# One expert tile instead of two kept in SBUF for the final sum, with a reordered second product, gather and normalisation

**Profiler page.** How to read it: one execution, slowest core, us unless ns; L and a number is a source line. 1 busy time by engine, 2 the same in 40 slices (tenths; PEclk the granted TensorE clock), 3 DMA queues, 4 the chain that set the end, 5 groups by cost and what they waited for, 6 DMA issues and landing times.

```text
span 171.0 us, 3710 instructions
## 1 busy us (share of the span) xinstructions
PE 161.0 (94%) x1266; PEld 136.2 (80%) x1266; DVE 94.0 (55%) x316; ACT 85.9 (50%) x261; POOL 82.3 (48%) x194
## 2 busy tenths in 40 slices
PE   7989999999999899999889999999999999999970
PEld 5657777544888697779879999999999999999960
DVE  1013999998998982689270244322324564410883
ACT  0272555867553376772726347555555555554000
POOL 1299450975004203306775877777778752220031
PEclk9999999999999999996999999999999999999998
DMA  5999999999940000001221900000000100004303
GB/s 164 358 336 419 420 410 414 415 400 377 319 152 0 0 0 4 2 2 45 73 70 49 280 13 25 25 24 23 27 22 29 48 23 27 23 27 119 117 0 108
DMA packets 14248, 23.05 MB, mean 135 GB/s; under 512 B 1847, under 2 KB 11284, under 8 KB 14102
## 3 DMA queue, kind: packets, MB, share of 16 engines
q1 hardware_dynamic: 11856, 19.15, 31.3%
q0 software_dynamic: 1184, 2.28, 3.9%
q10 hardware_dynamic: 1190, 1.38, 2.4%
HBM read 17.56 MB, written 5.25 MB: 133 GB/s over the span
## 4 chain that ended last, share of the span: by engine, by line
PE 79%; DMA 6%; POOL 4%; DVE 3%; ACT 3%; issue 1%; SPq 1%; DVEq 0%; POOLq 0%
PE ps L1381 21%; PE ps L1394 19%; PE ps L1154 10%; DMA arena<-in_x 6%; PE ps L1234 5%; POOL base L460 3%; PE ps L1306 3%; PE ps L1350 3%; PE ps L1341 2%; PE ps L1291 2%; PE ps L1292 2%; PE ps L1366 2%; PE ps L1432 2%; PE ps L1202 1%; PE ps L1205 1%
## 5 line engine op out<-in xcount | busy, mean ns | idle before, releaser
L807 DVE SCALAR_TENSOR_TENSOR conv<-conv,vecs 128x240 f32<-128x240 f32 (+1 forms) x94 | 34.2, 427 | 5.8 <-ACT conv L578 5.3
L1381 PE MATMUL ps<-conv 64*128 64x128 f32 x576 | 36.4, 278 | 1.0 <-issue 0.5
L1381 PEld LDWEIGHTS ps<-conv 64*128 64x128 f32 x576 | 33.5, 188 | 4.5 <-issue 3.6
L1394 PE MATMUL ps<-w_s,conv 128*128 x192 | 34.1, 328 | 0.0
L1394 PEld LDWEIGHTS ps<-w_s,conv 128*128 128x128 f32 x192 | 30.8, 190 | 0.5 <-issue 0.2
L712 ACT ACTIVATE conv<-ps,conv 128x128 f32<-128x128 f32 x96 | 26.6, 375 | 8.8 <-PE ps L1381 8.5
L506 POOL DMA_INDIRECT slot_results<-arena,home x14 | 15.9, 1133 | 16.1 <-DVE arena L1090 12.0
L1090 DVE COPY arena<-ps 128x192 f32<-128x192 f32 x14 | 5.0, 358 | 30.8 <-PE ps L1394 30.8
L703 ACT COPY conv<-ps 128x256 f32<-128x256 f32 x16 | 6.0, 372 | 26.0 <-PE ps L1367 20.6
L1154 PE MATMUL ps<-arena 128*128 128x288 f32 x72 | 18.0, 408 | 0.6 <-DMA arena<-in_x 0.6
L1154 PEld LDWEIGHTS ps<-arena 128*128 128x128 f32 x72 | 13.5, 190 | 4.9 <-DMA arena<-in_x 0.8
(11 more groups left out here) (271 smaller groups left out, 271.2 us busy)
## 6 DMA issues: line engine op xcount, KB each, us to landing
w_s<-in_w SPq DMA_DIRECT2D x8, 579.0 KB, 16.8
w_s<-in_w SPq DMA_DIRECT2D x8, 576.0 KB, 17.4
arena<-in_x SPq DMA_DIRECT2D x4, 432.0 KB, 9.7
slot_rows<-zero SPq DMA_DIRECT2D x1, 1568.0 KB
pw_s<-in_pw SPq DMA_DIRECT2D x1, 1152.0 KB, 10.7
slot_results<-zero SPq DMA_DIRECT2D x1, 864.0 KB
arena<-slot_rows SPq DMA_DIRECT2D x1, 784.0 KB, 5.2
diag_s<-slot_results SPq DMA_DIRECT2D x4, 192.0 KB, 3.2
```

Source lines behind the costliest of these rows:

```text
L807: ins = nc.vector.scalar_tensor_tensor(out=o, in0=a, scalar=w, in1=o, op0=ALU.mult, op1=ALU.add)
L1381: last = mm(p1_ps[i % 2][h][:, c * P:(c + 1) * P], w1_cur[r, i % 2, (3 * c + k) * P:(3 * c + k + 1) * P], xs[r, i % 2, k * P:(k + 1) * P], ...
L1394: last = mm(y_ps[i % 2], hT[:, i % 2, k * P:(k + 1) * P], w2_flat[:, bass.ds(expert * (FK * D) + k * D, D)], start=(k == 0), stop=(k == FK ...
```

**Starting point.**

| what | value |
|---|---|
| time, median of 3 runs | 170.91 us (170.65 to 171.29) |
| the profiled execution's own time | 172.82 us |
| its span in the profile | 171.0 us |
| TensorE (PE) busy | 161.0 us, 94% |
| VectorE (DVE) busy | 94.0 us, 55% |
| ScalarE (ACT) busy | 85.9 us, 50% |
| GpSimd (POOL) busy | 82.3 us, 48% |
| chain that ended last, PE share | 79% |
| second products (L1394), all 16 tiles | 34.1 us |
| indirect stores of results (L506), 14 | 15.9 us |
| mean granted TensorE clock | 0.985 |

**Reference program.**

```python
h = _layernorm(h + attn(h))
# the ffn of h:
v = clip(x @ v_w + v_b, -3, 3)
G = bk_green_diag((-2.0 + v) - 1j)              # recursion along the 37 tokens
comb = top-2 of softmax(x @ gate_w + gate_b), normalised
hid = gelu(einsum('bnd,edf->bnef', x, w1) + b1)  # 8 experts, 192 -> 768
y = einsum('bnef,efd->bned', hid, w2) + b2       # 768 -> 192
ffn = einsum('bne,bned->bnd', comb, y) + bk_scale * (clip(feats(G)) @ out_w + out_b)
out = _layernorm(h + ffn)
```

**Change tried.** OWN goes from 2 to 1, so tile 14 is stored and loaded like the others, and only tile 15 is added from SBUF. The gather of its weights moves to the turn of tile 13 in GpSimd's loop. In the final sum TensorE now does all spectral products, then all products of the kept tile, each ahead of the loaded rows, instead of in turn by token tile. The first normalisation goes ahead of the statistics of token tile 3, the others behind all statistics. Tile 0's second product goes ahead of tile 1's first product; for this the transposed weights (`combt_ps`) move from PSUM banks 5 and 6 to 2 and 3, and the wait for their copy moves to the first product of tile 1. A small product that zeroes a PSUM region moves behind the centred rows.

```diff
-OWN = 2
+OWN = 1
...
-        combt_ps = psf[0:SPEC, 5 * 512:5 * 512 + NT * P]
+        combt_ps = psf[0:SPEC, 2 * 512:2 * 512 + NT * P]
...
-                elif done == SEQ + 8:
+                elif i >= S - 2 * OWN - 1 and i < S - OWN - 1:
+                    k = i - (S - 2 * OWN - 1)
                     pool.wait_ge(d_wd, 16)
                     pool.wait_ge(own_idx_rdy, 1)
-                    for k in range(OWN):
-                        nc.gpsimd.indirect_dma_start(
+                    nc.gpsimd.indirect_dma_start(
...
             for k, tiles in enumerate(last_groups):
                 for t in tiles:
+                    if t == 3:
+                        last_norm(0)
...
-                if k:
-                    last_norm(k - 1)
-            last_norm(len(last_groups) - 1)
+            for k in range(1, len(last_groups)):
+                last_norm(k)
...
+                token_rows(groups[g], slice(0, CEN))
                 if g == 1:
                     mm(tok_ps[NT - 1][:, D:], zero[:, 0:P], zero[:, 0:E + 1], start=True, stop=True)
-                token_rows(groups[g], slice(0, CEN))
                 token_rows(groups[g], slice(CEN, TW))
...
                 if i == 1:
                     pe.wait_ge(v_ev, 1)
+                    pe.wait_ge(combt_rdy, 1)
...
-                if i == 0:
-                    pe.wait_ge(combt_rdy, 1)
                 pe.wait_ge(hT_rdy, i + 1)
...
             pick_pair()
+            second_product(0)
             first_product(1)
-            second_product(0)
             first_product(2)
...
             pe.wait_ge(own_rdy, 1)
-            spectral_sum(0)
+            for t in range(NT):
+                spectral_sum(t)
             for t in range(NT):
                 own_sum(t, 0)
-                if t + 1 < NT:
-                    spectral_sum(t + 1)
-                own_sum(t, 1)
+            for t in range(NT):
                 loaded_sum(t)
```

More of the change, by code:

```diff
@@ L511, in _ @@
                     steps(done, done + 4)
-                elif done == SEQ + 8:
+                elif i >= S - 2 * OWN - 1 and i < S - OWN - 1:
+                    k = i - (S - 2 * OWN - 1)
                     pool.wait_ge(d_wd, 16)
                     pool.wait_ge(own_idx_rdy, 1)
-                    for k in range(OWN):
-                        nc.gpsimd.indirect_dma_start(
-                            out=own_s[:, k:k + 1], out_offset=None, in_=wd.rearrange("e (t o) -> (e t) o", o=1),
-                            in_offset=bass.IndirectOffsetOnAxis(ap=own_idx[:, k:k + 1], axis=0)).then_inc(d_own, 16)
+                    nc.gpsimd.indirect_dma_start(
+                        out=own_s[:, k:k + 1], out_offset=None, in_=wd.rearrange("e (t o) -> (e t) o", o=1),
+                        in_offset=bass.IndirectOffsetOnAxis(ap=own_idx[:, k:k + 1], axis=0)).then_inc(d_own, 16)
             pool.wait_ge(d_yd, 16 * (S - OWN))
```

**Estimate beforehand.** TensorE was taken to bound the kernel to about 159 us, then store, load, mixing and normalising. Terms: 170.9 + 4.4 + 0.5 − 0.5 = 175.3 us; predicted 175.2 us, range 173.8 to 176.3 us.

**Effect.** The kernel now needs 1.6% more time.

The kernel after takes 174.01 us (median of 9 executions, 173.43 to 176.27) against 171.09 us before (10 executions): ratio 1.0161, 95% interval 1.0127 to 1.0195, which is 2.2 to 3.3 us more; the ratio leaves out the one execution of 176.27 us, more than 1.5% above the fastest of its kernel. Its profiled execution took 173.63 us, with a span of 171.8 us.

What follows compares the result with a forecast made beforehand.

Steps and rivals of the forecast that it cites:

- TensorE bounds the kernel up to about 159 us, and then store, load and mixing do: Whole kernel: TensorE sets the time until about 159 us, then a chain of store, load, mixing and normalising sets the end.
- The first mixing 4.4 us later: Final loads: they wait for tile 14's store instead of tile 13's, putting first mixing near 162.6 us, +4.4 us.
- The spared products of the second kept tile buy nothing: Final sum: fewer TensorE products save no time, because TensorE by then waits for the mixing.
- The tail behind the mixing +0.5 us: After mixing: VectorE's 0.54 us wait for TensorE goes, but it waits for GpSimd's power before the first normalisation; +0.5 us.
- The head −0.5 us: Kernel head: tile 0's second product fills TensorE's 0.46 us wait for the pair's rows to be copied; −0.5 us.
- the way to no slowdown: Head hides tile 0's whole 2.15 us second product, shorter TensorE tail returns 1.7 us: 171.5 us; chance of same time 0.03.
- The moved zero product 0: TensorE's queue: the small zeroing product only changes places there, so it costs 0.
- The gather goes into idle time of GpSimd: GpSimd's loop: the moved gather runs while GpSimd is idle; no time was added for it.

**Why the prediction was right in direction and too large.**

The main cause is that the loads wait for a later store. With one tile kept, the last stored slot tile is tile 14 and no longer tile 13. Counted from the start of the last two second products, its result is copied 4.35 us later than tile 13's was; the first mixing follows the copy by 5.55 us (before: 5.46 us), and everything to the end hangs on it: TensorE leaves the chain that ended last at 154.04 us, where before it stayed on it to 164.69 us. Going back to two kept tiles (with the sum's old order, which goes with them) brought the time from 174.01 to 170.73 us; one kept tile alone, put into the kernel before, took 175.23 us against 171.12 us for the kernel before measured beside it. The Trainium skill, DMA: Bandwidth & Descriptors, Anatomy of one DMA, puts a fixed cost of about 2.0 us on a DMA from GpSimd, most of it the wait until the write has been confirmed. The trace agrees in size: from the start of tile 14's store to the issue of the loads it is 2.36 us (154.70 to 157.06). How that time divides, no run here shows.

Step by step:

- *TensorE bounds the kernel up to about 159 us, and then store, load and mixing do.* Wrong for the kernel before: there the chain that ended last stays on TensorE's sum until 164.69 us, and the mixing was early. It was early by little, as VectorE waited only 0.54 us for TensorE behind it, so a mixing 4.4 us later still took over the end almost in full.
- *The first mixing 4.4 us later.* Right: 4.35 us to the copy and 0.09 us behind it.
- *The spared products of the second kept tile buy nothing.* Right: TensorE was done at 159.4 us and waited until the first mixed rows came at 160.5 us.
- *The tail behind the mixing +0.5 us.* The mechanism was right and the size near. VectorE's wait of 0.54 us for TensorE went, and it waited 0.65 us for GpSimd's first power ahead of the first normalisation. From the first statistics to the last normalisation it is 5.70 us, 5.35 us before, +0.35 us. With the old order of normalisations the same stretch is 4.71 us, so the new order takes 0.99 us, and the vanished wait for TensorE, with what went with it, gives 0.64 us.
- *The head −0.5 us.* Mis-sized: it is −0.92 us, though not the 2.15 us of a whole second product that the way to no slowdown asked for. Only the gap was counted. The products got shorter as well. In the old order the chain goes first, second, first, second product with 2.39, 2.15, 2.21 and 2.15 us; in the new one a second product behind the pair takes 1.95 us, two first products in a row 4.22 us and the next second product 2.21 us: 8.38 for 8.90 us, with a new issue gap of 0.04 us. From the end of the pair's products to tile 3's first product it is 11.73 us before and 10.81 us after, and with this move alone, made in the kernel before, it is 10.81 us too.
- *The moved zero product 0.* Right: from tile 2's first centred or zero product to the first ranking product it is 9.35 us before (64.40 to 73.75) and 9.36 us after (63.91 to 73.27).
- *The gather goes into idle time of GpSimd.* Right: it ran from 151.61 to 152.60 us, and GpSimd then still waited 2.10 us for tile 14's copy.
- *Missing in the sum: the mixing itself and the last store.* From the first mixing to the first statistics it is 4.51 us, 4.64 us before, −0.13 us. From the last normalisation's end to the span's end it is 1.98 us (169.82 to 171.8), 2.84 us before (168.16 to 171.0), −0.86 us. The sum is 4.35 + 0.09 − 0.92 − 0.13 + 0.35 − 0.86 = 2.88 us; the time rose by 2.2 to 3.3 us.

The result lay near the range's low end for two reasons: half of the head's gain was left out, and the last store landed earlier, which the rows of before could not tell. They make 0.42 and 0.86 us of the 1.5 us by which the forecast rise of 4.4 us was too large. The second was not foreseen and its cause is open, so that the result stayed inside the range of 173.8 to 176.3 us is partly luck.

Nothing was expected of the new order of the sum, and whether it limits the loss stays open. With one kept tile and the old interleaved order the times reached 176.09 us, and 177.15 us once at a mean clock of 0.964; with all products that don't need the loads ahead of the wait, and otherwise the same kernel, they stayed between 173.92 and 174.55 us. But the kernel after, which has the new order too, took 176.27 us once, also at 0.964. The intervals overlap, and no profile shows a long execution.

**What to carry to other kernels.**

What is kept on the chip at the end of a pipeline is worth not its own traffic but the position of the last item that must make the round trip through memory: count from the copy of the last stored item, not from the engine that is busy. Work that does not need the trip can stand ahead of an engine's wait for it: one kept tile took 174.43 us so, and 175.23 and 175.50 us with that work behind the wait, but the intervals overlap, so a gain is not shown. A dependent step of another engine is best placed behind independent work of the waiting one: the first normalisation cost 0.65 us of idle time ahead of tile 3's statistics and none behind them.

**What the runs showed of the hardware that was not expected.**

TensorE's granted clock fell to half in the tail of the kernel after. The stretches of after (us; busy us of TensorE, its weight loads, VectorE, ScalarE and GpSimd with instructions; granted clock; DMA share; GB/s):

```profile
160.00:165.00 5.00, 3.42 (x10) 1.73 (x10) 4.28 (x14) 0.00 (x0) 0.00 (x0) 0.80 0.27 88
165.00:170.00 5.00, 0.18 (x1) 0.00 (x0) 3.84 (x15) 0.00 (x0) 1.95 (x3) 0.50 0.13 42
```

It had waited about 1.1 us for the first mixed rows and then ran one short product at a time, with waits between. Half is the 1.2 GHz of its two levels. The Trainium skill, TensorE: Matmul & The Clock Gate, What's actually happening, says that activity sets the clock and that the idle state is the slow one; this stretch agrees with 0.50. The wait alone did not bring the fall: with one kept tile put into the kernel before, TensorE waited 2.75 and 2.87 us at that place in two profiled executions, had more products left behind the wait, and was granted 1.00 up to 170 us. The profiled execution of before had such a fall in mid-kernel, 0.72 in the stretch 76 to 82 us, where the kernel after was granted 1.00 for the same work.

The last output store landed later in all three traces with two kept tiles than in all five with one. The line of the output's stores, of the kernel after and then of the kernel after with two kept tiles again:

```profile
DMA to landing us min/median/max: 1.6/1.7/1.7
```

```profile
DMA to landing us min/median/max: 1.7/1.7/2.1
```

From the last normalisation's end to the span's end the traces with two kept tiles need 2.5 to 2.84 us and those with one 1.97 to 1.99 us. Neither the size nor the rows of that store changed, and no run here isolates the cause; it stays open.
